# Rings of six slot tiles and weights, records in five parts, one dense group moved ahead of the edge groups

## What was changed

- One dense group, the short one of 84 partitions, moves from the dense stage to the early stage: early 8 -> 9 groups (rounds of 4, 4 and 1), dense 9 -> 8 (4 and 4).
- Slot tiles and their weights have rings of six (`WIDE`) instead of four. The sixth slot tile is `zeros`, which the zeroing of the scratch no longer needs by then (VectorE waits for `s_zero` ahead of the edge groups).
- The records come in five parts: three into `agg`, 33 columns into what is later weight tiles 4 and 5, 3 columns into the sixth slot tile. No part waits for another to be read.
- SP loads slot tiles 4 and 5 behind the key shift, ahead of the last dense round's loads.
- The gathers of x and of the slots share semaphores (`gathered`), with an offset.

The diff, cut to its core:

```
+WIDE = 6
-EARLY = 2 * U
-DENSE_ONLY = GD - MIXED - EARLY
-FIRST = dict(early=MIXED, dense=MIXED + EARLY, mix=0)
+DENSE_ONLY = 8
+EARLY = GD - MIXED - DENSE_ONLY
+FIRST = dict(early=MIXED + DENSE_ONLY, dense=MIXED, mix=0)
-QUART = TS // 4
+REC_PARTS = (0, (TS - 36) // 3, (TS - 36) // 3 * 2, TS - 36, TS - 3, TS)
...
-        w_ring = [rel_w[:, h * TW:(h + 1) * TW] for h in range(RING)]
+        w_ring = [rel_w[:, h * TW:(h + 1) * TW] for h in range(WIDE)]
-        wide_flat = [sb(f"wide{h}", [P, T * WD]) for h in range(RING)]
+        wide_flat = [sb(f"wide{h}", [P, T * WD]) for h in range(WIDE - 1)] + [zeros]
-        rec_in = [agg[:, h * QUART * WD:(h + 1) * QUART * WD] for h in (0, 1, 2, 0)]
+        rec_in = [agg[:, REC_PARTS[h] * WD:REC_PARTS[h + 1] * WD] for h in range(3)] + \
+            [rel_w[:, 4 * TW:4 * TW + 33 * WD], wide_flat[WIDE - 1][:, 0:3 * WD]]
...
 # vector
-            rounds(dve, EARLY, U, lambda i, us: dense("early", i, us))
+            rounds(dve, EARLY, U, lambda i, us: dense("early", i, us), last=REST)
             dve.wait_ge(tab_out, 16 * 2)
+            dve.wait_ge(s_zero, 16 * (2 + GS))
...
-            rounds(dve, DENSE_ONLY, U, lambda i, us: dense_rounds.append((i, us)), last=REST)
+            rounds(dve, DENSE_ONLY, U, lambda i, us: dense_rounds.append((i, us)))
-            for h in range(4):
-                dve.wait_ge(s_rin[h], 16)
-                ins = dve.tensor_copy(slot_rec[:, h * QUART:(h + 1) * QUART, :],
+            for h in range(5):
+                dve.wait_ge(s_rin[min(h, 3)], 16 if h < 3 else 32)
+                ins = dve.tensor_copy(slot_rec[:, REC_PARTS[h]:REC_PARTS[h + 1], :],
                                       rec_in[h].rearrange("p (t w) -> p t w", w=WD)[:, :, D:D + 3])
-                if h == 0:
-                    step(ins, "quarter_read")
...
 # sync
-            for h in range(4):
-                if h == 3:
-                    sp.wait_ge(s_dve, DV["quarter_read"])
-                sp.dma_start(rec_in[h], sv[:, h * QUART * WD:(h + 1) * QUART * WD]).then_inc(s_rin[h], 16)
+            for h in range(5):
+                sp.dma_start(rec_in[h], sv[:, REC_PARTS[h] * WD:REC_PARTS[h + 1] * WD]).then_inc(s_rin[min(h, 3)], 16)
...
             for j in range(RING):
                 load_slots(0, j)
             shift_keys()
+            for j in range(RING, WIDE):
+                load_slots(0, j)
             for i, us in dense_rounds[1:]:
                 load_nodes("dense", i, us)
...
-                        if j + RING < GS:
-                            load_slots(l, j + RING)
+                        if j + WIDE < GS:
+                            load_slots(l, j + WIDE)
...
                     if s == 1 and l < L - 1:
-                        for j in range(RING):
+                        for j in range(WIDE):
                             load_slots(l + 1, j)
...
 # in load_slots, to_slots, edge, turn_slots, slot_products and POOL's fetches RING becomes WIDE, as here
-                        pool.wait_ge(s_turned, n - RING + 1)
+                        pool.wait_ge(s_turned, n - WIDE + 1)
```

More of the change, by code:

```diff
@@ L403, in build @@
         s_pe = sem("tensor_step")
-        x_got = [sem(f"x_gathered{h}") for h in range(XRING)]
+        gathered = [sem(f"rows_gathered{h}") for h in range(XRING)]
+        X_ROWS = [16 * T * per_buffer(2 * GE, XRING, h) for h in range(XRING)]
         x_put = [sem(f"x_rows_stored{h}") for h in range(XRING)]
@@ L419, in build @@
         scales = [0]
-        wide_out = [sem(f"wide_scattered{h}") for h in range(RING)]
+        wide_out = [sem(f"wide_scattered{h}") for h in range(WIDE)]
         s_rin = [sem(f"records_loaded{h}") for h in range(4)]
@@ L423, in build @@
         s_std = sem("y_std")
-        slot_loaded = [sem(f"slot_loaded{h}") for h in range(RING)]
-        weights_in = [sem(f"tile_weights_loaded{h}") for h in range(RING)]
-        fetched = [sem(f"fetched{h}") for h in range(RING)]
+        slot_loaded = [sem(f"slot_loaded{h}") for h in range(WIDE)]
+        weights_in = [sem(f"tile_weights_loaded{h}") for h in range(WIDE)]
         s_turned, s_copied = sem("slots_turned"), sem("slots_copied")
@@ L1194, in _ @@
                 sp.wait_ge(hid_out[u], 16 * HID_STORES[u])
-            rounds(sp, EARLY, U, lambda i, us: load_nodes("early", i, us))
+            rounds(sp, EARLY, U, lambda i, us: load_nodes("early", i, us), last=REST)
             sp.wait_ge(S["v2_ready"], at("v2_ready", "early", U + EARLY))
@@ L1205, in _ @@
             dense_rounds = []
-            rounds(sp, DENSE_ONLY, U, lambda i, us: dense_rounds.append((i, us)), last=REST)
+            rounds(sp, DENSE_ONLY, U, lambda i, us: dense_rounds.append((i, us)))
             load_nodes("dense", *dense_rounds[0])
-            for b in range(RING):
-                sp.wait_ge(wide_out[b], 16 * T * per_buffer(GE, RING, b))
+            for b in range(WIDE):
+                sp.wait_ge(wide_out[b], 16 * T * per_buffer(GE, WIDE, b))
             sv = slot_rows[0].rearrange("(p t) w -> p (t w)", p=P)
-            for h in range(4):
-                if h == 3:
-                    sp.wait_ge(s_dve, DV["quarter_read"])
-                sp.dma_start(rec_in[h], sv[:, h * QUART * WD:(h + 1) * QUART * WD]).then_inc(s_rin[h], 16)
+            for h in range(5):
+                sp.dma_start(rec_in[h], sv[:, REC_PARTS[h] * WD:REC_PARTS[h + 1] * WD]).then_inc(s_rin[min(h, 3)], 16)
             def shift_keys():
@@ L1389, in to_slots @@
             def to_slots(g):
-                b = g % RING
+                b = g % WIDE
                 pool.wait_ge(wide_ready, g + 1)
@@ L1405, in _ @@
                     look_up(g + LEAD)
-            for b in range(RING):
-                pool.wait_ge(wide_out[b], 16 * T * per_buffer(GE, RING, b))
+            for b in range(WIDE):
+                pool.wait_ge(wide_out[b], 16 * T * per_buffer(GE, WIDE, b))
             pool.wait_ge(s_dve, DV["indices_ready"])
@@ L1436, in _ @@
                                 in_offset=bass.IndirectOffsetOnAxis(ap=lidx[:, j * T + k:j * T + k + 1], axis=0),
-                                bounds_check=EP - 1, oob_is_err=False).then_inc(fetched[b], 16)
+                                bounds_check=EP - 1, oob_is_err=False).then_inc(gathered[b], 16)
                     else:
-                        pool.wait_ge(s_turned, n - RING + 1)
+                        pool.wait_ge(s_turned, n - WIDE + 1)
                         for k in range(T):
@@ L1442, in _ @@
                                 out=wide_flat[b][:, k * D:(k + 1) * D], out_offset=None, in_=rows_of[l][:, :],
-                                in_offset=bass.IndirectOffsetOnAxis(ap=row_i[:, j * T + k:j * T + k + 1], axis=0)).then_inc(fetched[b], 16)
+                                in_offset=bass.IndirectOffsetOnAxis(ap=row_i[:, j * T + k:j * T + k + 1], axis=0)).then_inc(gathered[b], 16)
                 for h in range(2):
@@ L1554, in dense @@
                     act.dma_start(node_rows(out, FIRST[stage] + i * U + u, p), orow[u][0:p, :]).then_inc(S[f"stored{u}"], 16)
-            rounds(act, EARLY, U, lambda i, us: dense("early", i, us))
+            rounds(act, EARLY, U, lambda i, us: dense("early", i, us), last=REST)
             for g in range(GE):
@@ L1566, in _ @@
                 root_std("edge", "var_ready", "std_ready", s // U, [(u, P)], 0)
-            rounds(act, DENSE_ONLY, U, lambda i, us: dense("dense", i, us), last=REST)
+            rounds(act, DENSE_ONLY, U, lambda i, us: dense("dense", i, us))
             def copy_slots(l, j):
@@ L1800, in dense @@
                 root_2(stage, i, us)
-            rounds(pe, EARLY, U, lambda i, us: dense("early", i, us))
+            rounds(pe, EARLY, U, lambda i, us: dense("early", i, us), last=REST)
             for g in range(GE):
@@ L1817, in _ @@
             dense_rounds = []
-            rounds(pe, DENSE_ONLY, U, lambda i, us: dense_rounds.append((i, us)), last=REST)
+            rounds(pe, DENSE_ONLY, U, lambda i, us: dense_rounds.append((i, us)))
             dense("dense", *dense_rounds[0])
@@ L1851, in turn_slots @@
                 n = slot_no_of(l, j)
-                b = n % RING
-                pe.wait_ge(fetched[b], 16 * T * nth_use(n, RING))
+                b = n % WIDE
+                pe.wait_ge(gathered[b], X_ROWS[b] + 16 * T * nth_use(n, WIDE))
                 if n >= 2:
@@ L1875, in slot_products @@
                                  slots_t[n % 2][k % 2][:, (k // 2) * P:(k // 2 + 1) * P],
-                                 w_ring[n % RING][:, k * 2 * D:(k + 1) * 2 * D], start=l == L - 1, stop=True,
+                                 w_ring[n % WIDE][:, k * 2 * D:(k + 1) * 2 * D], start=l == L - 1, stop=True,
                                  skip_group_check=True)
```

32 lines of the change are left out of this document (16 added, 16 removed).

## What the kernel has to compute

```
# block 0: GIN with batch norm, inside a residual and a layer norm
neigh = segment_sum(h[src], dst, N)
y = relu(((1 + eps) * h + neigh) @ W1 + b1) @ W2 + b2
x = layernorm(h + h + relu(batchnorm(y) * gamma + beta))
# block 1: three relational layers (RGCN), R = 50 edge types, in a residual and a layer norm
def rgcn(x, w_rel, w_root, bias):
    seg = dst * R + etype                    # mean over the edges of one (node, type)
    s = segment_sum(x[src], seg) / max(count, 1)
    return einsum("nrd,rde->ne", s, w_rel) + x @ w_root + bias
h1 = relu(rgcn(x, w0...)); h2 = relu(rgcn(h1, w1...))
out = layernorm(x + rgcn(h2, w2...))
```

## Where the time went without the edit

| | |
|---|---|
| median of 3 runs | 3206.51 us (3200.33 to 3207.99) |
| the profiled execution | 3210.69 us, span 3208.9 us |
| POOL busy | 2295.7 us (72%), 2316 instructions |
| VectorE busy | 1877.3 us (59%) |
| TensorE busy | 1630.9 us (51%), granted clock 0.766 on average |
| ScalarE busy | 687.3 us (21%) |
| DMA | 434 MB, 135 GB/s on average |
| chain that ended last, by engine | POOL 12%, issue 4%, others 1% or less |

### Profiler output for the unedited kernel

One profiled execution on the slowest core, in us unless ns is written; L12 is line 12 of the kernel. 1 busy time (PEld: TensorE's weight loads), 2 busy tenths in 40 slices (PEclk: granted clock), 3 DMA queues, 4 the chain that ended last, 5 costly groups with the idle time before them and its releaser, 6 DMA issues. The chain is left out here.

```text
span 3208.9 us, 31783 instructions
## 1 busy us (share of the span) xinstructions
PE 1630.9 (51%) x7444; PEld 1146.1 (36%) x7551; DVE 1877.3 (59%) x6683; ACT 687.3 (21%) x1413; POOL 2295.7 (72%) x2316
## 2 busy tenths in 40 slices
PE   0298987825456436565444566554446664441000
PEld 0143433414344224454333455444344543341000
DVE  7865855736688555445766444467644446666341
ACT  0043333411111113332111233211122221110000
POOL 7777777767777445776776777677777767774776
PEclk9999999967666668877777788777778786775555
DMA  6788887732455447664432466453345532221110
GB/s 182 168 264 240 263 278 209 222 87 88 122 160 160 176 104 232 169 162 117 107 83 82 134 170 170 118 117 91 87 106 143 143 105 65 65 59 57 44 44 19
DMA packets 373591, 434.32 MB, mean 135 GB/s; under 512 B 114805, under 2 KB 215676, under 8 KB 372764
## 3 DMA queue, kind: packets, MB, share of 16 engines
q1 hardware_dynamic: 251920, 282.22, 30.2%
q0 software_dynamic: 72960, 61.83, 9.5%
q10 hardware_dynamic: 48524, 88.23, 8.1%
HBM read 284.70 MB, written 198.23 MB: 150 GB/s over the span
## 5 line engine op out<-in xcount | busy, mean ns | idle before, releaser
L1452 POOL DMA_INDIRECT gath<-msg_rows,addr_i x600 | 598.2, 997 | 214.3 <-issue 205.2
L1441 POOL DMA_INDIRECT wide<-rows,row_i x448 | 436.4, 974 | 138.8 <-issue 136.0
L1434 POOL DMA_INDIRECT wide<-dst_rows,lidx x224 | 229.4, 1024 | 166.0 <-issue 67.4
L1702 PE MATMUL bank<-ident,vr 128*128 128x128 f32 x392 | 102.1, 412 | 471.4 <-DVE vr L857 471.4
L1486 ACT ACTIVATE lns<-lns,const 128x8 f32<-128x8 f32 (+1 forms) x247 | 74.0, 299 | 1188.5 <-DVE lns L840 1187.5
L1001 DVE SCALAR_TENSOR_TENSOR vr<-vr,keep,gath 128x64 f32<-128x64 f32 x597 | 170.8, 286 | 210.2 <-DMA gath<-msg_rows,addr_i 191.3
L1466 POOL DMA_INDIRECT out_dram<-vr,last_i x200 | 206.6, 1033 | 98.9 <-issue 60.6
L1393 POOL DMA_INDIRECT slot_rows<-wide,addr_i x200 | 205.9, 1030 | 63.1 <-issue 60.7
L1385 POOL DMA_INDIRECT rec<-node_table,srci x200 | 198.7, 993 | 67.9 <-issue 67.9
L1702 PEld LDWEIGHTS bank<-ident,vr 128*128 128x128 f32 x392 | 72.1, 213 | 487.3 <-DVE vr L857 481.9
L985 DVE TENSOR_TENSOR ring_d<-bank,inv 128x256 f32<-128x256 f32 x168 | 71.1, 425 | 224.3 <-PE bank L1874 223.9
(11 more groups left out here) (289 smaller groups left out, 4483.5 us busy)
## 6 DMA issues: line engine op xcount, KB each, us to landing
tile_w<-rel_all SPq DMA_DIRECT2D x448, 96.0 KB
rel_w<-tile_w SPq DMA_DIRECT2D x168, 256.0 KB, 4.3
xr<-in_x_dram SPq DMA_DIRECT2D x101, 256.0 KB, 5.5
node_hid<-aT ACTq DMA_DIRECT2D x97, 256.0 KB
msg_rows<-ring_d SPq DMA_DIRECT2D x84, 256.0 KB, 4.8
xr<-node_hid SPq DMA_DIRECT2D x81, 256.0 KB
out_dram<-orow SPq DMA_DIRECT2D x81, 256.0 KB
rows<-ring_s ACTq DMA_DIRECT2D x56, 256.0 KB, 3.7
```

Source lines behind the costliest of these rows:

```text
L1434: pool.indirect_dma_start(out=wide_flat[b][:, k * D:(k + 1) * D], out_offset=None, in_=dst_rows[0][:, :], in_offset=bass.IndirectOffsetOnA ...
L1441: pool.indirect_dma_start(out=wide_flat[b][:, k * D:(k + 1) * D], out_offset=None, in_=rows_of[l][:, :], in_offset=bass.IndirectOffsetOnAx ...
L1452: pool.indirect_dma_start(out=gath[b][:, k * D:(k + 1) * D], out_offset=None, in_=padded_msgs[:, :], in_offset=bass.IndirectOffsetOnAxis(a ...
L1702: ins = pe.transpose(dest[:, j * p:(j + 1) * p], rows[0:p, j * P:(j + 1) * P], ident[0:p, 0:p])
```

## A guess before measuring

The prediction took the number of indirect DMAs times their pace, plus POOL's waits, as the bound. A gain of 49.2 at tile 7 less 0.7 for look-ups gave 48.5, from 3206.5 to 3158.0 us, range 3146 to 3176.

## Timing with the edit

New time over old: 0.9846, so faster.

The changed kernel takes 3156.78 us in the median of eight runs (3151.25 to 3159.74), the kernel before 3205.7 in ten: a ratio of 0.9846, 95% interval 0.9836 to 0.9857, or 48.9 us less. The forecast was 3158.0 in a range of 3146 to 3176. The profiled execution took 3161.29 us (span 3159.5), 49.4 less than the 3210.69 of before; the granted clock over the span was 0.771 of full speed instead of 0.766.

The account below looks back on a forecast made before the run.

Parts of the forecast that it names:

- POOL's waits set the time: Whole kernel: time is indirect DMAs at their pace plus POOL's waits; gain must come from 98.7 us at layer 0's slot phase.
- The moved group: Ninth dense group, moved ahead of the edges: 17.7 us leave VectorE's path; hidden by the look-up wait, 0 to 5 late.
- The look-ups, +0.7: POOL's look-ups beside the ninth group's row scalings: POOL loses 0.5 to 1 us, taken as +0.7.
- Records in five parts: Record copies behind the edges: no wait for the fourth part, POOL's tile 0 starts 6.7 us earlier, at 1117.4.
- The key shift, -10.5: SP's shift of the turned keys goes out at once, ends at 1128.5 instead of 1138.98: 10.5 us earlier.
- The dense round's loads: Last dense round's loads, issued by SP behind tiles 4 and 5 from about 1134: hidden, bounds 0 to 3 us.
- Rings of six: Layer 0 slot fetches: POOL runs six tiles before stalling, stall shrinks from 56.0 to 13.6; gain 49.2 us at tile 7.
- The second wait: POOL's further wait for a slot tile, after the stall at the ring's end: kept at 3.52 us.
- (a): Rival at the slot fetches: ring adds nothing, POOL stalls at tile 4 as now; gain 27.5, 3179 us; chance 0.06.
- (b): Rival ahead of the edges: ninth group costs a whole round, 44.2 us; gain 22, 3184; chance 0.08 including a milder form.
- (c): Rival at the slot fetches: no stall left, gain 66.3, 3140 us; needs first turn at 1175; chance 0.07.
- (d): Rival in the edge loop: each of 25 groups takes 13.1 us instead of 10.26, so slower, 3229 us; chance 0.03.

Follow-up runs that it names:

- the first of the two kernels that move the key shift: Against the changed kernel, SP issues the key shift behind four slot tiles, ahead of all weights, then the dense round's loads; 3161.08 us, ratio 0.9851.

## Review

### Why the prediction was right, and which of its steps missed

*POOL's waits set the time.* Shown. In all twelve kernels profiled, the stretch from the first gather of messages of layer 0 to the end of the span lasts 1716.5 to 1720.9 us (1719.4 before, 1720.9 after); what the kernels differ in lies ahead of it. That holds for the kernel with rings of four too (1719.9), so two more weight tiles in layers 1 and 2 gave nothing, as forecast.

*The moved group.* 17.7 predicted; 18.35 of stall, 17.9 counted from the first scatter, 14.9 by the medians. Ahead of the edges it is hidden, as forecast: the first scatter stands at 817.35. But two rows of the way there differ from what I had. I let VectorE's first edge sum wait for TensorE's product at 803.9. The product was there by 801.5 (TensorE ran it from 799.61 for 1.91 us), and what ended the wait was the store of the ninth group's own output, at 803.28: a dependence that the move made and that I had not listed. And I carried the first group's 13.1 us over unchanged, which left 0.3 us of cover. It took 9.1 (803.28 to 812.40), since the product of the source rows now lay ready (VectorE had waited 3.84 us for it before), and 3.92 us of cover were left. Both misses went to the safe side.

*The look-ups, +0.7.* Seen in single rows, but not in the sum. Two look-ups, each beside one of the ninth group's two pairs of row scalings (784.71 to 786.13 and 797.59 to 799.00), are longer than the usual 0.94 us, by 0.9 together, which lies in the forecast 0.5 to 1:

```profile
785.53 1.41 POOL L1386 DMA_INDIRECT rec<-node_table,srci  x1 [0.30 <-issue]
...
798.49 1.33 POOL L1386 DMA_INDIRECT rec<-node_table,srci  x1 [0.30 <-issue]
```

The busy time of all 200 is 198.7 us before and 199.7 after, but it lies between 198.7 and 200.2 in the ten further kernels, and at 199.1 in the one that has no moved group, so the sum does not tell the term from nothing. The Trainium skill (SBUF — State Buffer, Who interferes with whom) has the second of VectorE and GpSimd to issue block fully, which I had priced at 2.8 us. In these traces no look-up is longer than 1.46 us, 0.5 more than the usual 0.94, beside row scalings of 0.69; a sum of 2.8 is not seen.

*Records in five parts.* Tile 0 at 1116.50, forecast 1117.4; the wait for the fourth part is gone. The part that failed is a step behind it: I let SP issue the loads of tiles 0 to 3 by 1107, at the pace of before. They were out at 1117.04, because the pair of weight loads at 1087.62 held SP for 15.25 us, to 1102.87, while the records were still coming in (the last part landed at 1105.5). So the shift had none of the ten microseconds in hand that I gave it. It cost no more than 0.3 us, since the keys were turned at 1116.75.

*The key shift, -10.5.* The mechanism was right and the size was off: the inverse counts were ready at 1138.49 instead of 1152.07, 13.6 earlier, just past the early end of my bounds (13.3). The term that was too large is the 2.8 us for the four outputs of the dense round, which I had put behind the bytes of the tiles. ScalarE issued these outputs from 1108.97 to 1113.3, and they lengthened nothing: the shift's first DMA went out at 1117.09 and its second, which waits until the first has landed, at 1122.82, about when I had let the tiles' bytes end (1122.3), and from 1122 to 1124 the DMA engines were 0.08 busy. I had also read the 8.06 us of before as the shift's way without a queue. It had the queue in it, since the tiles' bytes went on to 1136; that is why the changed kernel takes about the same, 8.3 us from the issue to VectorE. Without the weights ahead of it the shift takes 4.5 and 4.6 us, as the two kernels that move it show.

*The dense round's loads*, priced at 0 to 3: nothing in the changed kernel (the round starts 0.96 us behind the inverse counts), but not by much; with the key shift done 5 us earlier and these loads issued 6.7 us later they became the bound.

*Rings of six.* First turn at 1186.68 (forecast 1189.0: the 3.1 of the keys, less a dense round 0.7 longer), reload and fetch of tile 6 4.81 behind it (4.79), stall 12.60 (13.6). The second wait, which I kept at 3.52, was 2.56. So at tile 7 the gain was 52.6 and not the forecast 49.2. At the end it is 49.4: 3.2 us were lost again. That the gain came out within 1 us of the forecast is luck in so far as two misses cancel: 3 us too little for the key shift, and a loss that I had not listed. Of the loss 1.9 us stand in the wait for the last messages, which was

```profile
1489.53 0.97 POOL L1452 DMA_INDIRECT gath<-msg_rows,addr_i  x1 [9.13 <-DMA msg_rows<-ring_d]
```

in the kernel before and 11.04 after, and 1.6 in the stretch behind it, less 0.2 in the fetches between. I take both for the difference of one execution from another: in the other kernels that wait is 9.6 to 13.1, the most of it with the ring of four, and the stretch varies by 4.4 us. No run repeats one kernel's profile, so this is argued and not shown.

*The rivals.* (a) The ring adds nothing: the kernel with the ring of four is 22.1 us slower. (b) The edges start late: not with one group; with five it happens (852.37). (c) No stall left: it needs a ring of eight, or, an estimate from 12.60 + 2.56, a first turn some 15 us earlier, which no kernel with a ring of six had. (d) The edge loop as the bound: the copies of the look-ups run from 816.3 to 1062.4, 10.25 us apart, as before.

### What to carry to other kernels

Where an engine runs ahead of another through a ring, one more buffer is worth one tile's time until the stall is gone and nothing after that; the row to read is the stall at the ring's end, and the same reordering can lose 27 us with a short ring and win 9.6 with a long one. A wait on an idle engine is a place for work up to its length, and behind that the price is nearly full, so count the wait again after each move. Moving one issue forward on a queue moves what it overtakes back: write down the next consumer of each of them. In the first of the two kernels that move the key shift, the inverse counts came 5 us earlier, and the dense round, waiting for its loads, still began 3 us later.

### What I had not expected of the hardware

An issue is not free of what was issued before it. SP, whose issue of one plain load takes 0.3 to 1 us in these rows, sat 15.25 us in one pair of weight loads behind the records (7.8 MB in five loads, by the 5.85 MB of 168 columns out of 224), and 19.35 us in four small tile loads in the kernel that put the weights later. In both one single issue took 14.56 of it: the seventh load counted from the first part of the records, a weight load in one and a tile load in the other. The program has no wait between these issues, and SP came free within 3 us of the landing of the last part of the records (1102.87 against 1105.5, and 1107.93 against 1107.0). Whether it is the bytes or the number of the loads in flight that holds SP, no run here shows. A program order on SP that looks like "issue now, wait later" was thus held at the issue itself, and what stood behind it, as the key shift here, waited too.
